# Moving a batch's lora steps to other rounds of VectorE's queue, and filling TensorE's idle start from a tile of zeros

## The edit

The first batch's lora_t, lora_a, lora_a_lo, lora_b and lora_b_lo go from rounds 4, 4, 7, 5, 7 to 3, 4, 5, 5, 6. In a round, they stand ahead of the front steps of tile 1 that the same round has. The fillers read out_tok, which GpSimd clears first, instead of the identity; they wait for that alone, and there are seven instead of six (the one in front of w_fold reads out_tok too). TensorE waits for the identity behind the fillers.

```diff
-WARM_UP = 6
+WARM_UP = 7
...
-    for batch, at in ((0, (4, 4, 7, 5, 7)), (1, (27, 27, 28, 29, 30))):
+    for batch, at in ((0, (3, 4, 5, 5, 6)), (1, (27, 27, 28, 29, 30))):
         for n, name in enumerate(("lora_t", "lora_a", "lora_a_lo", "lora_b", "lora_b_lo")):
             put(at[n], name, batch)
...
-        ident_zero = sem("ident_zero")
+        filler_ready, ident_zero = sem("filler_ready"), sem("ident_zero")
...
             def keep_busy(bank):
 
-                mm(bank[:, 0:P], ident[:], ident[:], start=True, stop=True)
-
-
-
-            pe.wait_ge(ident_ready, 1)
+                mm(bank[:, 0:P], out_tok[:, 0, 0:P], out_tok[:, 0, 0:P], start=True, stop=True)
+
+
+
+            pe.wait_ge(filler_ready, 1)
             for n in range(WARM_UP):
                 keep_busy(acc[:, 0])
+            pe.wait_ge(ident_ready, 1)
...
             g = nc.gpsimd
+            g.memset(out_tok[:, 0, 0:P], 0.0).then_inc(filler_ready, 1)
             g.memset(ident[:], 0.0).then_inc(ident_zero, 1)
```

## What the kernel has to compute

```python
def _L3_cond_ref(hidden_states, expert_ids, wi, wo, common_wi_a, common_wi_b, ...):
    x = hidden_states
    hidden_i = jnp.einsum('bsd,fd->bsf', x, wi)
    hidden_i += ALPHA * jnp.einsum('bsr,fr->bsf', jnp.einsum('bsd,rd->bsr', x, common_wi_a), common_wi_b)
    hidden_i += _expert_lora(x, expert_ids, experts_wi_a, experts_wi_b)
    hidden_i = jax.nn.relu(hidden_i)
    hidden_o = jnp.einsum('bsf,df->bsd', hidden_i, wo)
    hidden_o += ALPHA * jnp.einsum('bsr,dr->bsd', jnp.einsum('bsf,rf->bsr', hidden_i, common_wo_a), common_wo_b)
    hidden_o += _expert_lora(hidden_i, expert_ids, experts_wo_a, experts_wo_b)
    return hidden_o
...
x = x + _L0_cond_ref(x, itok_B_0_7, L0_cond_weight, L0_cond_bias)      # x W[subject] + b
x = x + _L1_cond_ref(x, itok_B_0_8, L1_cond_W1, ...)                   # adapter of 64, layer norm
x = x + _L2_cond_ref(x, itok_B_0_15, L2_cond_fc1_w, ...)               # 256 -> 1024, gelu, -> 256
x = x + _L3_cond_ref(x, itok_B_0_7, L3_cond_wi, L3_cond_wo, ...)       # 256 -> 1024, relu, -> 256, with lora
```

## Baseline

| | |
|---|---|
| median of 3 runs | 233.78 us |
| profiled execution, its own time | 233.51 us |
| its span | 231.8 us |
| PE busy | 224.9 us (97%), 1124 matmuls |
| VectorE busy | 142.3 us (61%) |
| ScalarE busy | 110.3 us (48%) |
| GpSimd busy | 33.7 us (15%) |
| granted TensorE clock | 1.0 in every slice |
| chain that ended last | PE 77%, VectorE 10%, DMA 4%, issue 3% |

### Profiler output for the unedited kernel

One profiled execution on the slowest core, in us unless ns is written; L12 is line 12 of the kernel. 1 busy time (PEld: TensorE's weight loads), 2 busy tenths in 40 slices (PEclk: granted clock), 3 DMA queues, 4 the chain that ended last, 5 costly groups with the idle time before them and its releaser, 6 DMA issues.

```text
span 231.8 us, 3358 instructions
## 1 busy us (share of the span) xinstructions
PE 224.9 (97%) x1124; PEld 187.3 (81%) x1124; DVE 142.3 (61%) x236; ACT 110.3 (48%) x180; POOL 33.7 (15%) x34
## 2 busy tenths in 40 slices
PE   7999999989999999999999999999999999999993
PEld 6988798867888888688898888888888888889993
DVE  1676767997758939985679846363734493226222
ACT  2636874866647563237674623264466352222220
POOL 2920002202004440500000100000043421000000
PEclk9999999999999999999999999999999999999999
DMA  4499574446457111551050013100320002304102
GB/s 142 121 350 119 73 106 108 69 69 101 66 87 123 28 16 17 81 77 14 3 84 8 0 29 49 17 0 0 48 45 0 0 0 42 45 7 66 27 0 90
DMA packets 73303, 13.49 MB, mean 58 GB/s; under 512 B 68910, under 2 KB 72838, under 8 KB 73286
## 3 DMA queue, kind: packets, MB, share of 16 engines
q1 hardware_dynamic: 72534, 12.74, 31.0%
q10 hardware_dynamic: 528, 0.52, 0.6%
q0 software_dynamic: 224, 0.01, 0.1%
HBM read 10.11 MB, written 2.10 MB: 53 GB/s over the span
## 4 chain that ended last, share of the span: by engine, by line
PE 77%; DVE 10%; DMA 4%; issue 3%; ACT 2%; POOL 1%; POOLq 1%; DVEq 0%; SPq 0%
PE hid_ps L742 12%; PE hid_ps L744 11%; PE hid_ps L743 11%; PE acc L742 10%; PE acc L743 10%; PE acc L744 9%; DMA bias_raw<-in_L_cond_experts_b_dram 3%; PE acc L963 1%; PE acc L962 1%; DVE stats L1266 1%; PE acc L961 1%; DVE hid_lo L1165 1%; DMA idx<-in_itok_B_dram 1%; PE pairs L747 1%; PE pairs L857 1%
## 5 line engine op out<-in xcount | busy, mean ns | idle before, releaser
L1151 ACT ACTIVATE hid_hi<-hid_ps 128x512 fp32r<-128x512 f32 x32 | 19.1, 597 | 56.6 <-PE hid_ps L744 56.6
L1344 DVE SCALAR_TENSOR_TENSOR hid_lo<-hid_ps,hid_hi 128x512 fp32r<-128x512 f32 x32 | 21.9, 684 | 31.7 <-ACT hid_hi L1151 31.7
L1146 ACT ACTIVATE hid_hi<-hid_ps,bias 128x512 fp32r<-128x512 f32 x32 | 22.0, 688 | 36.1 <-PE hid_ps L744 36.0
L1165 DVE TENSOR_TENSOR hid_lo<-hid,hid_hi 128x512 fp32r<-128x512 f32 x32 | 22.0, 691 | 12.9 <-ACT hid L1149 12.8
L742 PE MATMUL hid_ps<-res_hi,fc_hi 128*128 128x512 f32 x64 | 25.7, 401 | 1.0 <-DVE res_lo L1304 1.0
L742 PE MATMUL hid_ps<-res_hi,wi_hi 128*128 128x512 f32 x64 | 25.6, 400 | 0.2
L742 PE MATMUL acc<-hid_hi,fc_hi 128*128 128x512 f32 x64 | 25.7, 401 | 0.0
L744 PE MATMUL hid_ps<-res_hi,fc_lo 128*128 128x512 f32 x64 | 25.4, 396 | 0.0
L743 PE MATMUL acc<-hid_lo,fc_hi 128*128 128x512 f32 x64 | 25.4, 396 | 0.0
L744 PE MATMUL hid_ps<-res_hi,wi_lo 128*128 128x512 f32 x64 | 25.3, 396 | 0.0
L743 PE MATMUL hid_ps<-res_lo,fc_hi 128*128 128x512 f32 x64 | 25.3, 396 | 0.0
(11 more groups left out here) (193 smaller groups left out, 439.6 us busy)
## 6 DMA issues: line engine op xcount, KB each, us to landing
raw<-in_L_cond_fc_w_dram SPq DMA_DIRECT2D x3, 512.0 KB, 7.1
out_dram<-out_tok SPq DMA_DIRECT2D x24, 64.0 KB, 2.0
raw<-in_L_cond_wi_dram SPq DMA_DIRECT2D x16, 64.0 KB, 2.3
raw<-in_L_cond_wo_dram SPq DMA_DIRECT2D x32, 32.0 KB, 2.0
x_tok<-in_x_dram SPq DMA_DIRECT2D x16, 64.0 KB, 2.4
x_tok<-x_tok SPq DMA_DIRECT2D x32, 32.0 KB, 2.0
x_tok<-in_x_dram ACTq DMA_DIRECT2D x1, 512.0 KB, 3.5
raw<-in_L_cond_weight_dram SPq DMA_DIRECT2D x2, 256.0 KB, 3.7
```

What stands on the lines that cost most here:

```text
L1146: fn(dst, hid_ps[:, arg % 2], ACT.Gelu, bias=bias_fc1(j)).then_inc(hid_hi_s, 1)
L1151: fn(dst, hid_ps[:, arg % 2], ACT.Relu).then_inc(hid_hi_s, 1)
L1165: return v.tensor_tensor(lo, whole, hi.bitcast(F32), ALU.subtract)
L1344: v.scalar_tensor_tensor(out=hid_lo[:, s], in0=hid_ps[:, arg % 2], scalar=0.0, in1=hid_hi[:, s].bitcast(F32), op0=ALU.max, op1=ALU.subtrac ...
```

## Timing with the edit

Change in run time: -0.53%.

The changed kernel takes 232.49 us (median; 232.09 to 232.77) beside 233.67 us of the kernel before on the same chip: a ratio of 0.9947, 95% interval 0.9936 to 0.9958, so 1.0 to 1.5 us faster. The profiled execution took 232.09 us, with a span of 230.4 us.

What follows compares the result with a forecast made beforehand. It took TensorE to bound the kernel at the change's place, except where VectorE gets behind at the start of the second tile's layer 2 sums: 233.78 - 0.96, fillers 0, gives 232.8 us, 8 times in 10 between 232.3 and 233.6.

Steps and rivals of the forecast that it cites:

- moving the first batch's transpose into an idle stretch of VectorE: Round 3, VectorE idle 2.23 us from 33.8 us: the transpose fits, making VectorE's chain to res_lo 1.42 us shorter.
- TensorE's stall of 0.96 us: Before the up matmul at 51.04 us, TensorE waits for res_lo; the wait goes wholly, minus 0.96 us.
- the subtractions' new rounds: The two lora subtractions (1.48 us each) go to rounds 5 and 6, still ahead of res_lo, saving nothing by themselves.
- the fillers count nothing: At the kernel's start, seven fillers begin about 1.2 us instead of six at 1.66, end about the same: 0.
- The down matmuls kept their data: Down matmuls needing hid_lo: the fifth at 45.6 us gets it by 44.1, the sixth at 48.5 by 46.2.
- The forecast's slower case: A lora load landing at 36 us or later blocks VectorE's queue, adding a microsecond: 234.6 us; slower had chance 0.05.
- the bias load that the forecast named: At 15.3 us TensorE waits 0.2 us for a bias load landed at 15.2, swallowing any gain from quicker first turns.

## Review

### Why the forecast of 232.8 us was nearly right, and its account of which step pays was not

What was forecast: moving the first batch's transpose into an idle stretch of VectorE shortens by 1.42 us the work ahead of the second tile's res_lo, TensorE's stall of 0.96 us in front of phase 1 goes, the subtractions' new rounds save nothing by themselves, the fillers count nothing; 233.78 - 0.96 = 232.8 us. Measured: 232.49 us, ratio 0.9947 (0.9936 to 0.9958) to a kernel before at 233.67 us.

**The main cause.** TensorE no longer stands still in front of the first up matmul of phase 1, since res_lo of tile 1 is ready in time. Before, that matmul started at 51.04 us, 1.35 us after the start of the one ahead of it, where matmuls in a row stand 0.23 us apart: 1.12 us lost. After, it starts without a gap at 49.72. res_lo is ready because the transpose of lb_raw and a lora subtraction now lie where VectorE would stand idle: res_lo starts 12.77 us behind the second tile's first sums instead of 14.11. With the rounds changed alone the kernel took 232.23 us against 233.57 us (ratio 0.9951, 0.9936 to 0.9965), with the fillers changed alone 233.41 us (0.9997, 0.9986 to 1.0008).

**Right: which wait it was, and that it caps the gain.** With the two subtractions put behind res_lo, res_lo started at 46.81 us instead of the changed kernel's 48.70, and the kernel took 232.35 us (0.9952, 0.9939 to 0.9965), no less than with the change. TensorE is busy on both sides of the stall, and earlier data buy nothing more.

**Right: the place of the transpose; the start of res_lo in part by luck.** The forecast put the transpose into an idle stretch of 2.23 us ahead of the sums. The loads had landed; the transpose ran from 33.63 to 35.13 us without a wait. The down matmuls kept their data: the sixth hid_lo was done at 46.21 for a matmul at 48.54. res_lo started at 48.70, where 48.7 was forecast, but the way from the sums to it became 1.34 us shorter and not 1.42, and the sums came 0.11 us sooner, which the forecast did not count. It also came so early only because a subtraction had moved with the transpose, to which the forecast gave no part. The forecast's slower case, a load that lands late and costs a microsecond, did not come; its 234.6 us was added wrongly too, as 233.78 + 1 is 234.8 us.

**Wrong: that the transpose alone would do it.** The forecast took VectorE's row of instructions from 36 to 50 us for the only chain and subtracted the transpose from it. With only the transpose moved, the kernel took 233.31 us against 233.57 us (0.9995, 0.9987 to 1.0004), and TensorE's wait for res_lo was still 0.9 us. There is a second chain, right behind the first: TensorE's seventh up matmuls, ScalarE's two gelus (hid_hi and hid), hid_lo, and then both subtractions, since they stood behind that hid_lo in VectorE's queue. The kernel before shows how near it is. ScalarE, then VectorE, in order of time:

```profile
45.58 0.69 ACT L1149 ACTIVATE hid<-hid_ps,bias 128x512 f32<-128x512 f32 x1
```

```profile
46.41 0.67 DVE L1165 TENSOR_TENSOR hid_lo<-hid,hid_hi 128x512 fp32r<-128x512 f32 x1
```

ScalarE's hid was done at 46.27 and VectorE took it at 46.41: 0.14 us of slack. Of 1.5 us taken out ahead of that point, 0.14 could come through, and 0.16 did; the rest turned into idle time in front of hid_lo. That was 1.64 us, more than the 1.34 us left over, in part since the centring took 1.70 us in this trace instead of 2.17. With the fillers changed alone, where the centring took 1.63 us, VectorE already waited 0.29 us for that hid, with the transpose in its old place: the slack is no more than 0.14 us. The subtractions' new rounds matter because one of them fills that stretch. Moved alone, they did nothing (233.72 us, 1.0005, 0.9995 to 1.0015), as there was no idle time to fill; the transpose and just one subtraction moved gave all of it (232.13 us, 0.9938, 0.9919 to 0.9957). The two moves are not a sum: each is worth next to nothing alone, and together about 1.2 us. "They save nothing by themselves" was true and the wrong question.

That VectorE waits in front of ready work is what its queue does: it is in order. The Trainium skill, page "PSUM — Partial Sum Buffer", section "Engine vs sequencer instructions", says that the queues of ScalarE, VectorE and GpSimd are strict FIFO. The trace of the kernel with only the transpose moved agrees: 1.64 us idle ahead of hid_lo, with a subtraction behind it whose inputs had been ready since 41.3 us (ScalarE's la from 39.99, 1.27 us).

**Too small: the size of the stall.** The forecast took 0.96 us, the idle column. That counts from the modelled end of the matmul ahead (49.69 + 0.39), but matmuls overlap: the next would have started 0.23 us after the start of that one. From starts, the stall is 1.12 us; the first matmul behind it keeps the next one 0.31 us away instead of 0.23, which is 0.08 more. Counted over the whole trace: from the turn of the biases at 15 us to the end of the span it is 216.5 us before (231.8 - 15.32) and 215.2 after (230.4 - 15.22), so 1.3 us, of the 1.4 between the spans.

**Right: that the fillers count nothing; their reason only in part.** TensorE began at 1.14 instead of 1.66 us and stood at the first 512-column matmul at 8.02 instead of 8.33 us. Five microseconds on it was no longer ahead:

```profile
13.14 0.36 PE L871 MATMUL acc<-w_both,h_hi 128*128 128x256 f32 x1 [0.17 <-DVE h_lo L1166]
```

Before, that matmul started at 13.12. What swallowed the 0.31 us was not the bias load that the forecast named, but, ahead of it, the adapter's hidden layer: TensorE ran on and waited for its low part. ScalarE wrote its high part at 11.02 us (10.95 before), behind GpSimd's sum of the bias rows at 9.52 (9.53 before), which TensorE does not hurry. Only behind that do the biases come, at 15.22 instead of 15.32. In the run of the fillers alone the bias load did hold TensorE, 0.5 us, and a weight load 0.8 us.

### What to carry to other kernels

Before you subtract a piece of work from a chain, look for every wait that the engine would run into once it is early: for each step in the chain, compare when its input was ready with when it was taken. The smallest slack (0.14 us here) is about what the removal is worth on its own, and if an idle stretch opens there, work that stands behind the waiting step must be moved in front of it to get the rest. And measure a stall of TensorE from start to start of matmuls, not by the idle column.

### What was not expected of the hardware

- TensorE's clock rises at another moment in each run. The spacing of the fillers and the turns of x, from start to start, is first 0.21 us and then 0.11 us in the same program. The granted clock is listed as 1.0 for those slices, but the trace's first record of it, which says 1.0, begins at 4.03 to 7.37 us in the eight traces, and ahead of it there is none. In five of them it begins between two of these matmuls, and the spacing halves there. Six executions with the same six fillers and the same start needed 1.97, 1.97, 1.78, 1.67, 1.32 and 1.21 us for the eight turns of x. The Trainium skill, page "TensorE: Matmul & The Clock Gate", section "What's actually happening", says that the moment of the transition is run-variable for one and the same kernel, and gives 1.2 and 2.4 GHz as the levels; the trace agrees that it varies, and the two spacings stand to each other about as those levels do. One execution can't show what an earlier filler is worth.
- The start of the kernel varies more than the fillers could give: the turn of the biases came between 14.81 and 15.71 us in the six experiments and the two kernels, with the landing of loads, while what follows it took 216.4 to 216.6 us in every kernel with the stall and 215.2 to 215.3 in every kernel without. That split shows the effect of the change in single traces.
- In five of the eight traces one group of VectorE between 41 and 46 us is about 0.5 us longer than elsewhere: the four centring steps (2.17 us for 1.63 to 1.70, twice), the four steps of x2 (2.21 and 2.14 for 1.66) or the subtraction of la (1.92 for 1.48). Each time the longer instruction ran while GpSimd added up w_rows, which took 0.73 to 1.48 us. In the other three traces no instruction of VectorE there was more than 0.2 us longer, and GpSimd's addition took 1.94, 4.23 and 4.30 us instead. In the kernel before and in the one with the subtractions behind res_lo:

```profile
41.28 1.01 POOL L1432 TENSOR_TENSOR w_rows<-row_raw 64x256 f32<-64x256 f32 x1
```

```profile
42.11 4.23 POOL L1432 TENSOR_TENSOR w_rows<-row_raw 64x256 f32<-64x256 f32 x1 [1.13 <-DMA row_raw<-in_L_cond_b_dram]
```

  So the two engines look as if they held each other up; no kernel here took that addition away, so it is not shown. It does not make the stall: with the fillers alone changed VectorE had no such group, and res_lo still started 14.12 us behind the sums, a further sign of the second chain.
